# Graph network with two layers: node stages written out, rows loaded ahead, work moved between engines, scatters without a bounds check

### What is the reference?

```python
# layer 1 (_L0_gnn_ref); layer 2 gathers at src and sums at dst
w = relu(edge_feature @ W_fc1) @ W_fc2
xs, xv = s[dst], v[dst]                       # gathered rows after a linear map
tp = concat([w0 * xs, w3 * dot(xv, sh1), w1 * xs * sh1, w2 * xv, w4 * cross(xv, sh1)])
agg = segment_sum(tp, src, num_segments=N) / 32
out_s = agg_s @ W_out_s + skip_s
out_v = einsum('nmi,mk->nki', agg_v, W_out_v) + skip_v
gv = sigmoid(out_s[:, 64:96])[:, :, None] * out_v
x = layernorm(x + concat([silu(out_s[:, :64]), gv]))
# layer 2 (_L1_gnn_ref): the sums meet the skip by an angle, with no gate
angle = 0.1 * (ms @ W3) * node_attr / sqrt(96)
x = layernorm(x + cos(angle) * sc + sin(angle) * conv)
```

### What was edited?

The loop of a node stage is written out on all engines. A node stage's row loads get semaphores apart from those of the sums, and the first 8 (layer 1) or 14 (layer 2) row loads are issued once the edge stage has left their buffers. TensorE no longer waits for the last scatter and no longer runs four extra products before a node stage; its transposes wait for the rows alone. In the first node stage the sums of the vector part are added by TensorE (an identity product of 192 columns) for two of the four nodes, and for the other two by VectorE in PSUM; the norm of the last of the four is done by GpSimd and not by ScalarE. The scatters lose their `bounds_check` and `oob_is_err`.

```diff
--- before.py
+++ after.py
@@ -32,7 +32,6 @@
 OUT0 = 96 + V3
 OUT1 = D + 1
 EPS = 1e-5
-WARM_PRODUCTS = 4
...
@@ -98,14 +97,7 @@
 
 def run_turns(engine, total, unroll, lead, tail, body):
 
-    first = unroll * -(-4 // unroll)
-    last = (total - lead) // unroll * unroll
-    for s in range(-lead, first):
-        body(Turn(0, s, unroll, total))
-    with engine.Fori(first // unroll, last // unroll) as i:
-        for s in range(unroll):
-            body(Turn(i, s, unroll, total))
-    for s in range(last, total + tail):
+    for s in range(-lead, total + tail):
         body(Turn(0, s, unroll, total))
...
@@ -290,7 +282,8 @@
         by_cos = [sb("by_cos%d" % b, [P, BATCH, J]) for b in range(2)]
         by_sin = [sb("by_sin%d" % b, [P, BATCH, J]) for b in range(2)]
 
-        node_loaded, node_stored = ring("node_loaded", RING), ring("node_stored", RING)
+        x_loaded, sums_loaded, node_stored = ring("x_loaded", RING), ring("sums_loaded", RING), ring("node_stored", RING)
+        AHEAD = (8, 14)
...
@@ -382,8 +375,18 @@
                 for i in range(first, min(first + ZERO1_PER_QUAD, ZERO_DMAS[1])):
                     zero_part(sp, 1, i)
 
+        def load_x(sp, L, t):
+
+            b = t.slot(RING)
+            sp.dma_start(L.x[b].rearrange("p j w -> p (j w)"), group(L.x_dram, t, ROW)).then_inc(L.x_loaded[b], 16)
+
+        def load_x_ahead(sp, L):
+
+            for n in range(AHEAD[L.k]):
+                load_x(sp, L, Turn(0, n, RING, GROUPS))
+
         def sync_nodes(sp, L):
-            lead = 8 if L.k == 0 else 14
+            lead = AHEAD[L.k]
 
             def turn(s):
                 t = s.plus(lead)
@@ -394,15 +397,18 @@
                             sp.wait_ge(L.stored[b], 16 * served(L, t.plus(-RING)))
                         else:
                             sp.wait_ge(L.y_ready, t.n - RING + 1)
-                    sp.dma_start(L.x[b].rearrange("p j w -> p (j w)"), group(L.x_dram, t, ROW)).then_inc(L.loaded[b], 16)
+                    if t.back(lead):
+                        load_x(sp, L, t)
                     if L.k == 0 and t.back(L.agg_slots):
                         sp.wait_ge(L.t_ready, t.n - L.agg_slots + 1)
                         sp.wait_ge(L.o_done, t.n - L.agg_slots + 1)
-                    sp.dma_start(L.agg_flat[a], group(L.sums, t, L.sums_w)).then_inc(L.loaded[b], 16)
+                    sp.dma_start(L.agg_flat[a], group(L.sums, t, L.sums_w)).then_inc(L.sums_loaded[b], 16)
                 t = s.plus(-3)
                 if t.exists:
                     b = t.slot(RING)
                     sp.wait_ge(L.norm_ready, t.n + 1)
+                    if L.k == 0:
+                        sp.wait_ge(L.last_normed, t.n + 1)
                     res = L.x[b] if L.k == 0 else node_y[t.slot(Y_RING)][:, :, :]
                     sp.dma_start(group(L.out_dram, t, L.out_w), res.rearrange("p j w -> p (j w)")).then_inc(L.stored[b], 16)
...
@@ -426,9 +432,15 @@
             for a in range(2):
                 sp.dma_start(fc1[0][a * S:(a + 1) * S, a, S:2 * S], t_in["fc1_0"]).then_inc(s_setup, 16)
             sync_edges(sp, layers[0])
+            sp.wait_ge(layers[0].features_up, PAIRS)
+            load_x_ahead(sp, nodes[0])
             sp.wait_ge(layers[0].scattered, 64 * QUADS)
             sync_nodes(sp, nodes[0])
             sync_edges(sp, layers[1])
+            sp.wait_ge(layers[1].features_up, PAIRS)
+            sp.wait_ge(layers[1].geo_ready, PAIRS)
+            wait_stored(sp, nodes[0])
+            load_x_ahead(sp, nodes[1])
             sp.wait_ge(layers[1].scattered, 64 * QUADS)
             sync_nodes(sp, nodes[1])
             wait_stored(sp, nodes[1])
...
@@ -466,7 +478,7 @@
                 for pos, tile in enumerate(ACC_ORDER):
                     gp.indirect_dma_start(
                         L.sums, bass.IndirectOffsetOnAxis(ap=L.sidx[:, 4 * q + tile:4 * q + tile + 1], axis=0),
-                        L.acc[q % ACC_SLOTS][:, pos, :], None, bounds_check=TABLE - 1, oob_is_err=True, compute_op=ALU.add,
+                        L.acc[q % ACC_SLOTS][:, pos, :], None, compute_op=ALU.add,
                     ).then_inc(L.scattered, 16)
...
@@ -481,6 +493,8 @@
             b = t.slot(2)
             pool.wait_ge(L.varp_ready, t.n + 1)
             if t.back(2):
+                if L.k == 0:
+                    wait_apart(pool, L.last_normed, t.n - 1)
                 pool.wait_ge(L.norm_ready, t.n - 1)
             nc.gpsimd.tensor_tensor(node_rstd[b][:, :], node_varp[b][:, :], minus_half[:, 0:J], ALU.pow).then_inc(L.rstd_ready, 1)
...
@@ -494,10 +508,16 @@
                 t = s
                 if t.exists:
                     b, b16 = t.slot(Y_RING), t.slot(RING)
-                    wait_apart(pool, L.loaded[b16], 32 * served(L, t))
+                    wait_apart(pool, L.x_loaded[b16], 16 * served(L, t))
                     pool.wait_ge(L.silu_ready, t.n + 1)
                     pool.wait_ge(L.gated_ready, t.n + 1)
                     gp.tensor_tensor(node_y[b][:, :, :], node_y[b][:, :, :], L.x[b16][:, :, 0:D], ALU.add).then_inc(L.y_ready, 1)
+                t = s.plus(-3)
+                if t.exists:
+                    b, j = t.slot(2), J - 1
+                    wait_apart(pool, L.shift_ready, t.n + 1)
+                    gp.tensor_scalar(L.x[t.slot(RING)][:, j, 0:D], node_y[t.slot(Y_RING)][:, j, :], node_rstd[b][:, j:j + 1],
+                                     node_shift[b][:, j:j + 1], ALU.mult, ALU.add).then_inc(L.last_normed, 1)
 
             run_turns(pool, GROUPS, RING, 4, 3, turn)
...
@@ -711,7 +732,7 @@
                 if t.exists:
                     b, b16 = t.slot(2), t.slot(RING)
                     xt, x = xt_psum[b], L.x[b16]
-                    pe.wait_ge(L.loaded[b16], 32 * served(L, t))
+                    pe.wait_ge(L.x_loaded[b16], 16 * served(L, t))
                     if t.back(2):
                         wait_apart(pe, L.xt_ready, t.n - 1)
...
@@ -723,24 +744,29 @@
                     b, a = t.slot(2), t.slot(L.agg_slots)
                     o, xT = o_psum[b], node_xT[b]
                     pe.wait_ge(L.xt_ready, t.n + 1)
+                    if L.k == 0:
+                        wait_apart(pe, L.sums_loaded[t.slot(RING)], 16 * served(L, t))
                     if t.back(2):
                         pe.wait_ge(L.gated_ready if L.k == 0 else L.y_ready, t.n - 1)
                     for h in range(2):
                         two = slice(2 * h, 2 * h + 2)
-                        if L.k == 0:
+                        summed = L.k == 0 and h == 0
+                        if summed:
                             mm(o[:, two, 96:192], ident[:, :], L.agg[a][:, two, 96:192], start=True, stop=False)
                         for j in (2 * h, 2 * h + 1):
-                            mm(o[:, j, 0:so], xT[:, j * P:(j + 1) * P], ws[:, 0:so], start=L.k == 1, stop=L.k == 1)
-                            last = mm(o[:, j, so:so + V3], xT[:, (J + j) * P:(J + j + 1) * P], wv[:, :], start=L.k == 1, stop=L.k == 1 or j % 2 == 1)
+                            mm(o[:, j, 0:so], xT[:, j * P:(j + 1) * P], ws[:, 0:so], start=not summed, stop=not summed)
+                            last = mm(o[:, j, so:so + V3], xT[:, (J + j) * P:(J + j + 1) * P], wv[:, :], start=not summed, stop=not summed or j % 2 == 1)
                     last.then_inc(L.o_done, 1)
 
             run_turns(pe, GROUPS, RING, 4, 3, turn)
 
-        def pe_warm(pe, L):
-
-            pe.wait_ge(L.scattered, 64 * QUADS)
-            for _ in range(WARM_PRODUCTS):
-                nc.tensor.matmul(bank[0], ident[:, :], earlier[:, :], start=True, stop=True)
+        def pe_free(pe, L):
+
+            pe.wait_ge(L.pt_ready, PAIRS)
+            pe.wait_ge(L.x_ready, PAIRS)
+            pe.wait_ge(L.lhs_ready, PAIRS)
+            pe.wait_ge(L.acc_ready, 2 * QUADS)
+            pe.wait_ge(L.msg_ready, PAIRS)
...
         @block.tensor
         def _(pe):
@@ -749,7 +775,7 @@
             pe.wait_ge(s_zeros, 1)
             for k in range(2):
                 pe_edges(pe, layers[k])
-                pe_warm(pe, layers[k])
+                pe_free(pe, layers[k])
                 pe_nodes(pe, nodes[k])
...
                 if t.exists:
@@ -846,7 +873,7 @@
                     b, y = t.slot(2), node_y[t.slot(Y_RING)]
                     act.wait_ge(L.shift_ready, t.n + 1)
                     res = L.x[t.slot(RING)][:, :, 0:D] if L.k == 0 else y
-                    for j in range(J):
+                    for j in range(J - 1 if L.k == 0 else J):
                         last = f(res[:, j, :], y[:, j, :], ACT.Identity,
                                  bias=node_shift[b][:, j:j + 1], scale=node_rstd[b][:, j:j + 1])
                     last.then_inc(L.norm_ready, 1)
...
@@ -1017,6 +1044,7 @@
                     dve.wait_ge(L.tanh_ready, t.n + 1)
                     if t.back(Y_RING):
                         dve.wait_ge(L.norm_ready, t.n - Y_RING + 1)
```

(14 more changed lines are left out.)

### Where does the old version spend its time?

One profiled execution on the slowest core, in us unless ns is written; L12 is line 12 of the kernel. 1 busy time (PEld: TensorE's weight loads), 2 busy tenths in 40 slices (PEclk: granted clock), 3 DMA queues, 4 the chain that ended last, 5 costly groups with the idle time before them and its releaser, 6 DMA issues.

```text
span 2807.7 us, 65541 instructions
## 1 busy us (share of the span) xinstructions
PE 2437.4 (87%) x18244; PEld 2317.2 (83%) x18244; DVE 2080.1 (74%) x9067; ACT 1785.5 (64%) x4087; POOL 2110.6 (75%) x2139
## 2 busy tenths in 40 slices
PE   5899999876729999999997988988886799999997
PEld 5889999765629999999996878888885788888886
DVE  5777888644408888887886766766663899999998
ACT  3444555322209999998996444444442799999998
POOL 7843777887757777776775888888885788888988
PEclk9999999988769999999998999999998999999999
DMA  9997898878969999999993444444444999999994
GB/s 361 412 413 227 182 228 203 199 151 191 224 128 325 315 315 302 317 316 309 301 313 118 74 74 72 77 72 75 73 70 90 318 318 320 315 315 315 316 318 172
DMA packets 324752, 648.07 MB, mean 231 GB/s; under 512 B 41265, under 2 KB 146737, under 8 KB 316337
## 3 DMA queue, kind: packets, MB, share of 16 engines
q1 hardware_dynamic: 248144, 576.92, 60.4%
q0 software_dynamic: 75264, 67.79, 16.6%
q10 hardware_dynamic: 1120, 0.88, 0.1%
HBM read 338.00 MB, written 307.42 MB: 230 GB/s over the span
## 4 chain that ended last, share of the span: by engine, by line
PE 53%; issue 17%; POOL 11%; DMA 7%; DVE 6%; ACT 4%; POOLq 1%; SPq 0%; DVEq 0%; ACTq 0%
PE wide L659 8%; PE wide L636 6%; PE wide L734 6%; PE wide L733 5%; PE wide L731 4%; PE wide L683 4%; DMA hid<-in_hidden_in 3%; PE wide L680 3%; ACT arena L850 3%; PE wide L669 3%; POOL sums L467 3%; POOL arena L454 3%; DMA sums<-arena,sidx 3%; PE wide L646 3%; PE wide L718 3%
## 5 line engine op out<-in xcount | busy, mean ns | idle before, releaser
L467 POOL DMA_INDIRECT sums<-arena,sidx x392 | 638.5, 1629 | 272.4 <-issue 186.0
L850 ACT ACTIVATE arena<-arena,node_shift,node_rstd 128x160 f32<-128x160 f32 x1568 | 684.7, 510 | 13.7 <-POOL node_shift L593 10.7
L733 PE MATMUL wide<-w_skip_s,same 128*128 128x96 f32 (+1 forms) x3136 | 584.3, 268 | 59.8 <-DVE arena L1080 59.5
L734 PE MATMUL wide<-w_skip_v,same 128*128 128x96 f32 x3136 | 629.1, 282 | 0.0
L733 PEld LDWEIGHTS wide<-w_skip_s,same 128*128 128x128 f32 x3136 | 495.8, 192 | 99.7 <-issue 99.2
L485 POOL TENSOR_TENSOR node_rstd<-node_varp,minus_half 128x4 f32<-128x4 f32 x392 | 398.5, 1017 | 203.9 <-DVE node_varp L1054 154.1
L734 PEld LDWEIGHTS wide<-w_skip_v,same 128*128 128x128 f32 x3136 | 478.0, 193 | 0.0
L835 ACT ACTIVATE same<-wide 128x1024 f32<-128x1024 f32 x392 | 393.5, 1004 | 83.3 <-PE wide L719 83.3
L767 ACT ACTIVATE wx<-wide 128x896 f32<-128x896 f32 (+1 forms) x196 | 164.4, 839 | 398.0 <-PE wide L637 394.3
L997 DVE BATCH_NORM_STATS2 node_stats<-arena 128x6 f32<-128x160 f32 x1568 | 390.4, 311 | 0.1
L718 PE MATMUL wide<-ident,arena 128*128 128x128 f32 x1568 | 364.3, 273 | 1.2 <-DMA arena<-sums 1.2
(11 more groups left out here) (112 smaller groups left out, 5297.9 us busy)
## 6 DMA issues: line engine op xcount, KB each, us to landing
sums<-zeros SPq DMA_DIRECT2D x32, 2376.0 KB, 22.0
arena<-sums SPq DMA_DIRECT2D x196, 384.0 KB, 5.1
sums<-zeros SPq DMA_DIRECT2D x132, 483.0 KB
arena<-in_x_rows SPq DMA_DIRECT2D x196, 322.0 KB, 4.2
x_rows<-arena SPq DMA_DIRECT2D x196, 322.0 KB, 3.9
arena<-x_rows SPq DMA_DIRECT2D x196, 322.0 KB, 3.6
arena<-sums SPq DMA_DIRECT2D x196, 322.0 KB, 4.7
out_rows<-arena SPq DMA_DIRECT2D x196, 320.0 KB, 3.3
```

What stands on the lines that cost most here:

```text
L467: gp.indirect_dma_start(L.sums, bass.IndirectOffsetOnAxis(ap=L.sidx[:, 4 * q + tile:4 * q + tile + 1], axis=0), L.acc[q % ACC_SLOTS][:, po ...
L733: mm(o[:, j, 0:so], xT[:, j * P:(j + 1) * P], ws[:, 0:so], start=L.k == 1, stop=L.k == 1)
L734: last = mm(o[:, j, so:so + V3], xT[:, (J + j) * P:(J + j + 1) * P], wv[:, :], start=L.k == 1, stop=L.k == 1 or j % 2 == 1)
L850: last = f(res[:, j, :], y[:, j, :], ACT.Identity, bias=node_shift[b][:, j:j + 1], scale=node_rstd[b][:, j:j + 1])
```

### What were the times without the change?

| what | value |
|---|---|
| busy share of the span | PE 87%, PEld 83%, POOL 75%, DVE 74%, ACT 64% |
| mean granted clock of TensorE | 0.954 of full speed |
| last scatter of layer 1 issued | 825.7 us |
| last norm of the first node stage on the chain | 1506.0 us |
| last scatter of layer 2 on the chain lands | 2164.5 us |
| HBM traffic | 338 MB read, 307 MB written |

### What did the forecast say?

The prediction took GpSimd, which writes the indirect DMAs, to bound the edge stages. It summed 75 + 80 (edge stages) + 55 (straight code 50, moved work 5) + 10 (early rows) = 220 us, thus about 2610 us, range 2560 to 2775.

### Faster or slower?

Faster: a run takes 2.8% less time than it did.

The changed kernel takes 2749.99 us (2743.27 to 2754.96, 4 runs) against 2828.94 us before (2826.0 to 2838.19, 4 runs), a ratio of 0.9717 with a 95% interval of 0.9688 to 0.9746: about 79 us faster, where 220 us were forecast. The profiled execution's span is 2750.9 us, with a mean granted clock of TensorE of 0.952.

What follows compares the result with a forecast made beforehand.

Steps and rivals of the forecast that it cites:

- Most of the 0.6 us between a scatter and a gather is the bounds check: Edge stages: without the check GpSimd saves 2.4 us per four edge tiles; gain 75 us in the second, 80 in the first.
- the scatters on GpSimd bound the edge stages: Edge stages: GpSimd, writing the indirect DMAs, sets the pace; a scatter costs it 1629 ns, a gather 1005 ns.
- Straight code gives back 50 us: First node stage: writing out the loop returns some 0.25 us a group, 50 us over 196 groups.
- The moved work adds only 5 us: First node stage: moving a norm to GpSimd and a sum to VectorE leaves both near 3.1 us a group; 5 us.
- Loading rows ahead saves some 10 us: Node stages: loading rows ahead saves some 10 us at the two stage starts.
- The strongest way to slower: Node stages: scatters cost the same, written-out code loses 118 us against 65 us gained; about 2880 us; slower 0.06.
- The other branch: Edge stages: if accumulation, not the check, costs the 0.6 us, only some 65 us gain remain, about 2760 us.

### Why was the prediction right in its direction and wrong in its size?

The main cause of the 79 us: in the first node stage TensorE set the pace, and the change took one of its two identity products per group away, which VectorE does in its place. With both vector sums put back on TensorE and everything else as changed, the kernel took 2790.4 us, a ratio of 0.9871 to the kernel before, where the whole change reaches 0.9717; the difference of 0.0154 is 44 us. With sums and norm both put back the ratio was 0.9885, with the norm alone put back 0.9729: the same 44 us for the sums. The rest, a ratio of 0.9885 or about 32 us, came without any work being moved, with straight code (node stages written out in place of loops) and early loads of the rows together; the two were not run apart. With both sums back and straight code TensorE was busy for all of 500 us, and the chain of work that ended last ran through its products alone.

- "Most of the 0.6 us between a scatter and a gather is the bounds check", worth 75 and 80 us in the two edge stages. This step failed, and with it 155 of the 220 us. A scatter takes 1623 ns without the check and 1629 ns with it; written in place of added, it takes 1053 ns. The check is free and the accumulation costs the 0.6 us. What a shorter scatter would bring was near: without accumulation the two edge stages lost 78 and 100 us. That the scatters on GpSimd bound the edge stages was right; the part of the instruction that carries the price was guessed from a comparison in which two kinds differed in check, accumulation and direction at once.
- "Straight code gives back 50 us, as ScalarE idles 37.3 us in 500 us, once per loop pass." The stops were real, but their price was read off the wrong engine. TensorE's gaps in the same window were 12.2 us: it had work left while VectorE stood. Of ScalarE's 37.3 us, too, only 28.2 were waits for VectorE. With the old division of work and straight code the first node stage took 663 us against 684, and about 2 us of these 21 are its earlier start; a second trace of the old loop had 696 us, so straight code gave 19 to 31 us there.
- "The moved work adds only 5 us, as VectorE and GpSimd come near 3.1 us a group." This was the term that paid, 44 us for the sums; for the norm some 5 us in the trace (619 against 614 us), while the timed intervals overlap. In straight code TensorE had no gap at all with both sums (500.00 of 500 us busy, 3.28 us a group); without one of them, 3.03 us. VectorE had room for the 342 ns: it was busy 419 of 500 us without the sum, and 500 with it, so at this pace it has no room for the second sum.
- "Loading rows ahead saves some 10 us." About right: from the last scatter's end to the first norm the second node stage needs 29.0 us and not 35.2, the first 21.8 and not 24.7. No run had the early loads alone.
- "The strongest way to slower is straight code that comes in slowly while the DMA engines are busy." It does not: the second node stage takes 638 to 639 us in straight code, with the first norm 6 us earlier than in the loop's 645 us. In these traces VectorE stopped in loops only. The other branch, some 2760 us if the 0.6 us is the price of accumulation, came out within some 10 us, but by luck: of its terms, straight code gave 19 us in the profiled executions and not 50, the moved work 49 and not 5, and the two errors cancelled.

The two parts are not additive. With the loop put back and the work divided as changed, the kernel took 2870.4 us, slower than before (1.0114), as VectorE then stopped about 4 us in each pass of both node stages. In the first it had stopped in the kernel before as well, yet TensorE waited 34.7 us in 500 there and not 12.2. The longer stops are not all of it: with the old division of work stops of 34.4 us in 500 cost TensorE 18.1, with the sum on VectorE stops of 36.8 us cost it 34.7. So the 44 us for the sums hold for straight code. In the second node stage the place of the code decided: 41 one-column writes on VectorE, read by nobody and ahead of the second edge stage in the otherwise unchanged kernel, moved the code of its second node loop and made the kernel 1.9% slower, with stops of about 4 us per pass in a stage that had none. The instruction queue moved 45 packets in 500 us there against 3 where the loop did not stop. The Trainium skill (Runtime: NRT & Kernel Launch, Instruction fetch mechanics) states that a taken branch to code outside the two blocks that an engine holds has to fetch it before the engine goes on. The traces agree as far as in that loop packets and stops appear and vanish together, 45 with stops and 3 without; straight code moved 51 packets in 500 us and did not stop. Which block a loop begins in is not shown by any run here.

### What carries over to other kernels?

Price a stop, or a move of work, by the gaps of the engine that sets the pace: 37 us of idle time on ScalarE hid behind a TensorE that lost 12. When two instructions differ in several things at once, name the price only after one thing alone was changed. A loop whose pass cost nothing cost 4 us a pass after 41 instructions were put ahead of it, so look for a stop once per pass, beside instruction packets, after each edit.

### What did the runs show of the hardware that was not expected?

- An accumulating indirect DMA took GpSimd 1623 ns to issue, a plain one with the same rows and indices 1053 ns; a bounds check added nothing measurable (1629 against 1623 ns).
- The same VectorE loop ran without a stop, or with one of about 4 us in each pass, with only its place in the program changed: 645 us against 696 us for the stage.
- A long stop was paid twice. After TensorE had stood 4.45 us its granted clock fell to 0.50, the level of 1.2 GHz, in the 3 us from 2370 us, and was back at 1.00 by 2376 us. In the first node stage of the kernel before, where a stop of VectorE from 1000 us on left TensorE idle for 1.38 us, it stayed at 1.00 up to 1009 us.
